# Row maxima 16 heads ahead of the scores, q and k projected from two-part operands, and a new order of the other work

## The chip, the cores and the metric

The kernel runs on one core of one Trainium2 chip. The metric is the device time of one execution in microseconds; lower is better. TensorE (PE) does the matmuls, VectorE (DVE), ScalarE (ACT) and GpSimd (POOL) do elementwise work, and SyncE (SP) issues most transfers. Each follows its own list of instructions and waits on semaphores.

## The reference, cut to what matters

```
x = x + attention(layernorm(x))       # x: 8 batches x 256 tokens x 128
        q, k = xn @ Wq.T + bq, xn @ Wk.T + bk ; v likewise     # 16 heads of 8
        q, k = q*cos + swap_pairs(q)*sin, ...                  # rotary
        softmax(q k^T / sqrt(8)) v  ->  @ Wo.T + bo
x = x + experts(layernorm(x))
        top 2 of 8 experts for each token, 384 places per expert
        place of a token = how many earlier (token, choice) pairs chose that expert
        relu(xe @ w1 + b1) @ w2 + b2, summed with the gates
```

## The kernel before, in words

The attention phase is a software pipeline over **steps** (`STEPS`, line 53, from -2 to 9). Each step has 16 heads, and every engine's program is the same double loop over step `s` and head `h`, with `if h == ...` lines that place the other work (TensorE from line 519, ACT from 726, DVE from 924; POOL once a step from 1100 and SP from 313). Work placed at head h comes behind that head's own instruction on that engine. `at(s, head, last)` (line 229) gives another place in step 8, and `live(b)` tells whether a batch exists.

The softmax needs the row maxima before the exponentials, so each score matrix is computed twice. `max_scores` (403, matmul at 405) computes it `LEAD` = 18 heads ahead, and `reduce` on DVE (827, at 832) takes the maxima. POOL's `split_max` (1057) splits the maxima of eight heads (a half) into two parts, TensorE turns them (`max_transpose`, 387), ACT copies them to `mT` (`copy_max`, 649), and SP moves them into two extra rows of the q operand (`move_max`, 300). Then `scores` (398, matmul at 400) gives scores less maxima, and ACT's `probs` (642, at 647) takes the exponential. `attend` (408) issues the two tiles of both. Even batches lie on partitions 0 to 63 of a `QK` tile, odd ones on 64 to 127 (`head_rows`, 217). Maxima go to three PSUM banks, scores to two.

q and k are projected by `project_qk`, and for the rotary's swapped columns by `project_swapped` (366 to 375, matmul at 368; plain fp32, for which the trace has two instructions each). In the steps both write `psB`, which is also the target of `project_v` and of the turned maxima. DVE's `rotate_qk` and `rotate_swapped` (810, at 815) multiply by cosine and sine, POOL's `split_rope` (242 to 254) adds them and splits the sum into two fp32r parts, and SP's `move` (284) places parts in the `QK` tile with six transfers. For an fp32r matmul the trace has one instruction.

Behind the scores of batch s come, over the next two steps: `values` in four parts (428), `o_transpose`, `normalise` (842), `on_transpose`, `project_out`, `copy_x1` (696, the residual sum), `norm2_stats` (852), POOL's `deviation2` (1036), `shift_norm2` (836), `norm2` on ACT (676), `xn2_transpose` (470), `router`, `choose` (862), `exp_gap`, `positions` (483), `place` (876), `second_rows` (700), and POOL's `dispatch` (1046): four scatters (line 1052) of a batch's rows to the experts' places in `rows`. The scatters wait for `place` and for `second_rows`. The experts start when the last scatter has landed. `blank_rows` (1090) fills `rows` and the spare part of the output beforehand. `spin` (354) issues filler matmuls (line 356), among them 12 at head 6 of step 8 (line 524).

Ahead of the steps, batches 0 and 1 are projected, and POOL computes the inverse deviations of batches 4 to 7 (`deviation1(4, BATCHES - 1)`, line 1086), for which DVE waits at head 1 of step -1 (line 930).

Of the kernel before, what the change touches and what calls it, by code (L numbers as in the profile page):

```python
# [36 lines left out]
LEAD = HEADS + 2  # L37
# [15 lines left out]
STEPS = range(-2, BATCHES + 2)  # L53
# [12 lines left out]
def build(nc, x, wts, cst, bo, w1, b1, w2, b2, out, rows):  # L66
# [4 lines left out]
    with ctx:  # L71
# [33 lines left out]
        xT = sb("xT", [128, BATCHES, T])  # L105
        rot1 = sb("rot1", [128, 2, T])
# [69 lines left out]
        stats1_ok, rstd1_ok, shift1_ok, xn1_ok = (sem(n) for n in ("stats1_ok", "rstd1_ok", "shift1_ok", "xn1_ok"))  # L176
        xT_ps, xT_ok, qk_ps, qs_ps, qk_ev, qs_ev = (
# [173 lines left out]
        def _(pe):  # L351
# [14 lines left out]
            def project(b, ps, cols, done):  # L366
                for n, c in enumerate(cols):
                    i = mm(ps[:, T * n:T * n + T], W[:, c:c + 128], xT[:, b], start=True, stop=True)  # L368
                i.then_inc(done, 1)

            def project_qk(b):
                project(b, psB, (W_Q, W_K), qk_ps)
# [146 lines left out]
            for s in STEPS:  # L519
                for h in range(HEADS):  # L520
# [16 lines left out]
                    if s == 0 and h == 0:  # L537
                        pe.wait_ge(xT_ok, 5)
                        pe.wait_ge(attn_bias_ok, 1)
                        pe.wait_ge(before_ok, 1)  # L540
                    if h == at(s, 1, 0) and live(s - 1):
                        values(s - 1, 3)
                    if h == at(s, 1, 0) and live(s - 2):
                        xn2_transpose(s - 2)
                    if h == 2 and live(s):
                        max_transpose(1, s)
# [4 lines left out]
                    if h == 5 and live(s - 2):  # L551
                        positions(s - 2)
                    if h == 5 and live(s):
                        values(s, 0)
                    if h == 7 and live(s + 1):
                        max_transpose(0, s + 1)
                    if h == at(s, 8, 1) and live(s - 1):
                        o_transpose(s - 1)
                    if h == 10 and live(s):
                        values(s, 1)  # L560
                    if h == at(s, 10, 2) and live(s - 1):
                        on_transpose(s - 1)
                    if h == at(s, 12, 4) and live(s - 1):
                        project_out(s - 1)
                    if h == 13 and s >= -1 and live(s + 3):
# [4 lines left out]
                    if h == 13 and live(s):  # L570
                        values(s, 2)
                    if h == 15 and s >= -1 and live(s + 3):
                        pe.wait_ge(qk_ev, s + 4)
                        project_swapped(s + 3, psB)
# [59 lines left out]
        def _(act):  # L634
# [91 lines left out]
            for s in STEPS:  # L726
                for h in range(HEADS):
                    if live(s):
                        probs(s, h)
                    if h == 1 and live(s - 2):  # L730
# [3 lines left out]
                    if h == at(s, 3, 1) and live(s - 1):  # L734
                        copy_o(s - 1)
                    if h == 3 and live(s - 2):
                        exp_gap(s - 2)
                    if h == 4 and live(s - 2):
                        second_rows(s - 2)
                    if h == 4 and live(s + 1):  # L740
                        copy_v(s + 1)
# [448 lines left out]
```

## Time and profile before

| | us |
|---|---|
| median of 3 runs | 255.86 (255.49 to 256.22) |
| the profiled execution | 255.07 |
| its span | 253.2 |
| prologue and step -1, to the first scores | 0 to 35.5 |
| steps 0 to 7 | 35.5 to 168.3 |
| last routing and scatters | 168.3 to 190.4 |
| experts and merging | 190.4 to 253.2 |

The profile is of one execution. Its page has the busy time of each engine, and the trace gives single instructions in order of time. Matmuls are pipelined, so the start of the next instruction tells more than the length of one. In brackets behind an instruction stands how long its engine had been idle and what ended that; several like instructions in a row are merged ("x13"). TensorE had a mean granted clock of 0.98 of full speed.

### The profile page before, as it was taken

What the parts mean: (1) busy time and instruction counts of PE and PEld (TensorE: products, weight loads), DVE (VectorE), ACT (ScalarE), POOL (GpSimd) and SP (SyncE); (2) the same over time, 40 slices, a digit from 0 to 9 for tenths busy, and PEclk for the clock granted to TensorE, in tenths of its full rate; (3) what the DMA queues carried; (4) which work ended last, traced back from release to release, by engine and by line L of the source; (5) the groups of instructions that cost most, each with busy time, mean ns of one, the idle gap of its engine ahead of it and who ended that gap; (6) DMA issues with size and microseconds to landing.
All of it is one profiled execution on the core that took longest, in us unless ns stands there. A gap on an engine that the chain in (4) does not pass through costs nothing.

```text
span 253.2 us, 5310 instructions
## 1 busy us (share of the span) xinstructions
PE 228.4 (90%) x1856; PEld 153.9 (61%) x1856; DVE 172.5 (68%) x491; ACT 128.5 (51%) x273; POOL 122.8 (48%) x200
## 2 busy tenths in 40 slices
PE   7899996999999999999999999989788999999224
PEld 2465554556666666667666665545334999999123
DVE  4888786788898998998988953114411787877233
ACT  7234466576686785875778877652201422332001
POOL 6675655060547646555563370631761366557500
PEclk9999999999999999999999999999999999999957
DMA  7334017605427138049160043100007211101187
GB/s 222 82 101 148 6 72 252 175 7 166 129 61 228 55 104 234 7 132 287 28 205 29 16 118 88 35 3 0 9 0 194 63 41 44 41 31 54 44 287 210
DMA packets 28203, 25.38 MB, mean 100 GB/s; under 512 B 3427, under 2 KB 23545, under 8 KB 28176
## 3 DMA queue, kind: packets, MB, share of 16 engines
q1 hardware_dynamic: 23984, 18.07, 24.6%
q0 software_dynamic: 2240, 4.97, 5.7%
q10 hardware_dynamic: 1952, 1.99, 2.5%
q8 instruction: 15, 0.25, 0.4%
q14 instruction: 12, 0.10, 0.1%
HBM read 10.36 MB, written 8.64 MB: 75 GB/s over the span
## 4 chain that ended last, share of the span: by engine, by line
PE 77%; DMA 8%; issue 4%; POOL 3%; ACT 3%; DVE 2%; SPq 1%; POOLq 1%; DVEq 0%
PE bank L400 18%; PE bank L437 12%; PE bank L618 8%; PE bank L368 6%; PE bank L356 5%; PE bank L405 5%; PE bank L600 2%; PE bank L604 2%; PE bank L601 2%; PE bank L466 2%; DMA QK<-mT 2%; PE bank L451 2%; POOL rows L1052 2%; DMA P<-pairs 2%; PE bank L383 2%
## 5 line engine op out<-in xcount | busy, mean ns | idle before, releaser
L832 DVE TENSOR_REDUCE negmax<-bank 128x2 f32<-128x512 f32 x128 | 83.1, 685 | 10.6 <-PE bank L405 9.6
L647 ACT ACTIVATE P<-bank 128x512 f32<-128x512 f32 x128 | 72.1, 594 | 26.7 <-PE bank L400 24.8
L400 PE MATMUL bank<-QK 64*128 64x256 f32 x256 | 56.8, 315 | 3.9 <-ACT P L647 1.9
L405 PE MATMUL bank<-QK 62*128 62x256 f32 x256 | 56.7, 314 | 0.0
L400 PEld LDWEIGHTS bank<-QK 64*128 64x128 f32 x256 | 37.0, 185 | 24.9 <-issue 14.5
L1052 POOL DMA_INDIRECT rows<-pay,dest x32 | 32.2, 1008 | 23.1 <-DVE pay L898 15.3
L356 PE MATMUL bank<-idle 128*128 128x512 bf16 (+1 forms) x138 | 38.5, 390 | 2.4 <-DMA rows<-pay,dest 1.3
L405 PEld LDWEIGHTS bank<-QK 62*128 62x128 f32 x256 | 37.1, 185 | 4.8 <-issue 2.7
L437 PE MATMUL bank<-P,VA 128*32 128x256 f32 x512 | 34.3, 385 | 0.7 <-ACT P L647 0.7
L1134 POOL DMA_INDIRECT pairs<-P,token x24 | 23.4, 975 | 16.8 <-DVE P L994 10.9
L356 PEld LDWEIGHTS bank<-idle 128*128 128x128 bf16 x138 | 13.7, 102 | 17.3 <-issue 5.0
L618 PE MATMUL bank<-w2s,P 128*128 128x128 f32 x192 | 23.0, 275 | 0.0
L618 PEld LDWEIGHTS bank<-w2s,P 128*128 128x128 f32 x192 | 22.2, 192 | 0.2 <-DVE P L972 0.2
L768 ACT ACTIVATE P<-bank,b1s 128x384 f32<-128x384 f32 x16 | 9.3, 582 | 23.9 <-PE bank L604 23.9
L437 PEld LDWEIGHTS bank<-P,VA 128*32 128x32 f32 x512 | 13.3, 109 | 10.9 <-ACT P L647 2.6
L368 PE MATMUL bank<-xT,W 128*128 128x256 f32 x64 | 17.6, 402 | 0.3 <-ACT xT L657 0.3
L1061 POOL TENSOR_SCALAR mparts<-negmax 128x16 fp32r<-128x16 f32 x16 | 3.3, 205 | 29.6 <-DVE negmax L832 29.5
L815 DVE SCALAR_TENSOR_TENSOR rot<-bank,W,C 128x256 f32<-128x256 f32 x32 | 13.9, 477 | 4.0 <-PE bank L368 4.0
L1021 POOL TENSOR_SCALAR rstd<-mv 128x2 f32<-128x2 f32 (+2 forms) x11 | 2.1, 195 | 25.3 <-DVE mv L859 21.7
L246 POOL TENSOR_TENSOR rope<-rot 128x512 f32<-128x512 f32 x7 | 9.0, 1281 | 9.1 <-DVE rot L815 9.1
L368 PEld LDWEIGHTS bank<-xT,W 128*128 128x128 f32 x64 | 11.0, 189 | 3.7 <-ACT xT L657 1.2
L972 DVE TENSOR_SCALAR P<-bank,b1s 128x384 f32<-128x384 f32 x16 | 9.9, 616 | 4.5 <-PE bank L604 4.4
(124 smaller groups left out, 341.1 us busy)
## 6 DMA issues: line engine op xcount, KB each, us to landing
QK<-parts SPq DMA_DIRECT2D x48, 128.0 KB
w1s<-w SPq DMA_DIRECT2D x8, 256.0 KB, 4.5
w2s<-w SPq DMA_DIRECT2D x8, 256.0 KB, 5.0
pairs<-blank SPq DMA_DIRECT2D x4, 512.0 KB, 4.4
rows<-blank POOLq DMA_DIRECT2D x2, 780.0 KB, 5.1
QK<-rows SPq DMA_DIRECT2D x8, 195.0 KB, 3.8
xin<-x SPq DMA_DIRECT2D x8, 128.0 KB, 4.2
P<-pairs SPq DMA_DIRECT2D x4, 256.0 KB, 5.1
```

Of the source, the lines that this page charges most:

```text
L356: mm(ps[:, 0:cols], idle[:, 0:128], idle[:, 0:cols], start=True, stop=True)
L368: i = mm(ps[:, T * n:T * n + T], W[:, c:c + 128], xT[:, b], start=True, stop=True)
L400: return mm(score_ps[h % 2][:, T * t:T * t + T], q[head_rows(b), h, 1, 128 * t:128 * t + 128], q[head_rows(b), h, 0, :], start=True, stop= ...
L405: return mm(max_bank(b * HEADS + h)[:, T * t:T * t + T], q[used, h, 0, 128 * t:128 * t + 128], q[used, h, 1, :], start=True, stop=True)
L437: i = mm(pv_ps[32 * j:32 * j + 32, T * grp:T * grp + T], VA[:, b % 2, c + 32 * j:c + 32 * j + 32], P[:, (4 * n + j) % 8, T * t:T * t + T], ...
L618: last = mm(ye[:, 128 * t:128 * t + 128], hT[:, c, 128 * t:128 * t + 128], w2s[:, e, c], start=(c == 0), stop=(c == CHUNKS - 1))
L647: fn(P[:, h % 8], score_ps[h % 2][:], ACT.Exp, scale=float(HD) ** -0.5).then_inc(prob_ok, 1)
L815: i = V.scalar_tensor_tensor(out=into[:, n], in0=ps[:, T * n:T * n + T], scalar=W[:, W_BIAS + first + n:W_BIAS + first + n + 1], in1=C[:, ...
L832: V.tensor_reduce(negmax[:, h // HALF, :, h % HALF], max_bank(g)[:].rearrange("p (t k) -> p t k", t=TILES), axis=AX.X, op=ALU.max, negate= ...
L972: V.tensor_scalar(hT[:, c], bank[c][:, 0:CAPACITY], b1s[:, e, c:c + 1], 0.0, ALU.add, ALU.max).then_inc(hV_ok, 1)
L1052: G.indirect_dma_start(out=rows, out_offset=bass.IndirectOffsetOnAxis(ap=dest[:, p, t, c:c + 1], axis=0), in_=pay[:, p, c, t], in_offset=N ...
L1134: G.indirect_dma_start(out=pairs, out_offset=bass.IndirectOffsetOnAxis(ap=token[:, e, t:t + 1], axis=0), in_=yg[:, e % 2, t], in_offset=No ...
```

## The change

`LEAD` becomes 16 and the steps begin at -1, so that the maxima taken beside the scores of batch s are always those of batch s+1, the same head. All other work of a step gets new places. q and k of batches 2 to 7 are projected from two fp32r parts of x and of the weights, three matmuls for each result; POOL makes the parts (`split_weights` once, `split_x` for each batch). `project_swapped(s+2)` comes at head 1 of step s, where before `project_swapped(s+3)` came at head 15. `norm2(s-2)` comes at head 0 instead of `norm2(s-1)` at head 15, but for the last two batches. The blank rows are sent at the end of POOL's step 0 and not in step -1.

```diff
-LEAD = HEADS + 2
+LEAD = HEADS
 W_Q, W_K, W_QS, W_KS, W_V, W_O, W_R = 0, 128, 256, 384, 512, 640, 768
...
-STEPS = range(-2, BATCHES + 2)
+STEPS = range(-1, BATCHES + 2)
 class Count:
...
+        wparts = sb("wparts", [128, 2, W_V], fp32r)
+        xparts = sb("xparts", [128, 2, 2, T], fp32r)
         rot1 = sb("rot1", [128, 2, T])
...
+        whi_ok, wparts_ok, xhi_ok, xparts_ok = (sem(n) for n in ("whi_ok", "wparts_ok", "xhi_ok", "xparts_ok"))
...
             def project(b, ps, cols, done):
-                    i = mm(ps[:, T * n:T * n + T], W[:, c:c + 128], xT[:, b], start=True, stop=True)
+                    y = ps[:, T * n:T * n + T]
+                    if b < 2:
+                        i = mm(y, W[:, c:c + 128], xT[:, b], start=True, stop=True)
+                    else:
+                        mm(y, wparts[:, 0, c:c + 128], xparts[:, b % 2, 0], start=True, stop=False)
+                        mm(y, wparts[:, 1, c:c + 128], xparts[:, b % 2, 0], start=False, stop=False)
+                        i = mm(y, wparts[:, 0, c:c + 128], xparts[:, b % 2, 1], start=False, stop=True)
                 i.then_inc(done, 1)
             def project_qk(b):
+                if b >= 2:
+                    pe.wait_ge(wparts_ok, 1)
+                    pe.wait_ge(xparts_ok, b - 1)
                 project(b, psB, (W_Q, W_K), qk_ps)
             def project_swapped(b, ps):
...
+                    if h == 1 and s >= 0 and live(s + 2):
+                        pe.wait_ge(qk_ev, s + 3)
+                        project_swapped(s + 2, psB)
                         values(s - 1, 3)
-                    if h == 2 and live(s):
+                    if h == 3 and live(s):
                         max_transpose(1, s)
-                    if h == 5 and live(s - 2):
+                    if h == 6 and live(s - 2):
                         positions(s - 2)
-                    if h == 5 and live(s):
+                    if h == 6 and live(s):
                         values(s, 0)
-                    if h == 7 and live(s + 1):
-                        max_transpose(0, s + 1)
                         o_transpose(s - 1)
-                    if h == 10 and live(s):
+                    if h == 8 and live(s):
                         values(s, 1)
+                    if h == (8 if s < 0 else 10) and live(s + 1):
+                        max_transpose(0, s + 1)
                         project_out(s - 1)
-                    if h == 13 and s >= -1 and live(s + 3):
+                    if h == 14 and live(s + 3):
                         pe.wait_ge(mT_ok, 2 * (s + 1) + 1)
-                    if h == 13 and live(s):
+                    if h == 15 and live(s):
                         values(s, 2)
-                    if h == 15 and s >= -1 and live(s + 3):
-                        pe.wait_ge(qk_ev, s + 4)
-                        project_swapped(s + 3, psB)
             pe.wait_ge(prob_ok, BATCHES * HEADS)
...
+                    if h == 0 and live(s - 2) and s < BATCHES:
+                        norm2(s - 2)
                         copy_xn2(s - 2)
-                    if h == at(s, 3, 1) and live(s - 1):
+                    if h == at(s, 4, 1) and live(s - 1):
                         copy_o(s - 1)
-                    if h == 3 and live(s - 2):
-                        exp_gap(s - 2)
-                    if h == 4 and live(s - 2):
-                        second_rows(s - 2)
                         copy_v(s + 1)
+                    if h == 4 and live(s - 2):
+                        exp_gap(s - 2)
                         norm1(6)
-                    if h == 8 and live(s + 1):
+                    if h == 6 and live(s - 2):
+                        second_rows(s - 2)
+                    if h == at(s, 10, 2) and live(s - 1):
+                        copy_on(s - 1)
+                    if h == (8 if s < 0 else 10) and live(s + 1):
                         copy_max(0, s + 1)
-                    if h == at(s, 10, 2) and live(s - 1):
-                        copy_on(s - 1)
-                    if h == at(s, 11, 2) and live(s - 1):
+                    if h == at(s, 12, 2) and live(s - 1):
                         copy_x1(s - 1)
-                    if h == at(s, 15, 5) and live(s - 1):
+                    if s >= BATCHES - 1 and h == at(s, 15, 5) and live(s - 1):
                         norm2(s - 1)
...
+                    if h == 0 and s >= 0 and live(s + 2):
+                        rotate_swapped(s + 2, psB)
                         choose(s - 2)
...
-                    if h == 12 and s >= -1 and live(s + 3):
+                    if h == 14 and live(s + 3):
                         rotate_qk(s + 3)
-                    if h == at(s, 14, 5) and live(s - 1):
+                    if h == at(s, 15, 5) and live(s - 1):
                         shift_norm2(s - 1)
-                    if h == 15 and s >= -1 and live(s + 3):
-                        rotate_swapped(s + 3, psB)
             def split_w1(e):
...
+            def split_weights():
+                pool.wait_ge(wqk_in, 16)
+                G.tensor_scalar(wparts[:, 0], W[:, 0:W_V], 1.0, 0.0, ALU.mult, ALU.add).then_inc(whi_ok, 1)
+                pool.wait_ge(whi_ok, 1)
+                G.tensor_tensor(wparts[:, 1], W[:, 0:W_V], wparts[:, 0].bitcast(fp32), ALU.subtract
+                                ).then_inc(wparts_ok, 1)
+            def split_x(b):
+                p = b % 2
+                pool.wait_ge(xT_ok, 2 + b // 2)
+                atleast(pool, qs_ps, b - 1)
+                G.tensor_scalar(xparts[:, p, 0], xT[:, b], 1.0, 0.0, ALU.mult, ALU.add).then_inc(xhi_ok, 1)
+                pool.wait_ge(xhi_ok, b - 1)
+                G.tensor_tensor(xparts[:, p, 1], xT[:, b], xparts[:, p, 0].bitcast(fp32), ALU.subtract
+                                ).then_inc(xparts_ok, 1)
             set_queries(0, 0).then_inc(q_set[0], 1)
...
+            split_weights()
             split_rope(pool, G, 1)
+            split_x(2)
             deviation1(4, BATCHES - 1)
...
             for s in STEPS:
+                if live(s + 1):
+                    split_max(s + 1, 0)
+                if s == -1:
+                    set_queries(1, 1).then_inc(q_set[1], 1)
+                    G.memset(QK[1][:, 0:HALF, 1].bitcast(fp32), 1.0).then_inc(k_set[1], 1)
                     dispatch(s - 2)
+                if live(s):
+                    add_residual(s)
                     split_max(s + 1, 1)
-                if s == -1:
-                    blank_rows()
-                if live(s):
-                    add_residual(s)
+                if live(s + 4):
+                    split_x(s + 4)
                     split_rope(pool, G, s + 3)
-                if live(s + 2):
-                    split_max(s + 2, 0)
-                if s == -2:
-                    set_queries(1, 1).then_inc(q_set[1], 1)
-                    G.memset(QK[1][:, 0:HALF, 1].bitcast(fp32), 1.0).then_inc(k_set[1], 1)
+                if s == 0:
+                    blank_rows()
             pool.wait_ge(pairs_set, 16 * 4)
```

## Rows read from the trace of the kernel before

**Rows 1.** The page, part 1: busy us, share of the span, instructions.

```profile
PE 228.4 (90%) x1856; PEld 153.9 (61%) x1856; DVE 172.5 (68%) x491; ACT 128.5 (51%) x273; POOL 122.8 (48%) x200
```

**Rows 2.** Stretches of steps 1, 3, 5, 6, 7: length, busy of each engine.

```profile
51.53:67.64 16.11, 15.93 (x160) 10.29 (x160) 13.46 (x27) 10.94 (x23) 5.97 (x12) 1.00 0.40 118
...
84.95:102.26 17.31, 17.13 (x173) 11.28 (x172) 15.45 (x47) 12.35 (x28) 9.95 (x16) 1.00 0.43 124
...
119.58:135.20 15.62, 15.30 (x168) 10.18 (x168) 13.90 (x45) 11.89 (x27) 8.96 (x14) 1.00 0.37 110
135.20:150.90 15.70, 14.98 (x162) 9.57 (x160) 12.78 (x41) 12.38 (x29) 6.89 (x14) 1.00 0.19 54
150.90:168.30 17.40, 17.40 (x140) 9.96 (x139) 3.82 (x26) 11.39 (x24) 6.24 (x12) 1.00 0.15 45
```

**Rows 3.** TensorE in order of time, end of step 1: start, us.

```profile
65.42 0.38 PE L400 MATMUL bank<-QK 64*128 64x256 f32 x1
...
66.58 1.13 PE L368 MATMUL bank<-xT,W 128*128 128x256 f32 x4
67.64 0.38 PE L400 MATMUL bank<-QK 64*128 64x256 f32 x1
...
68.30 1.07 PE L437 MATMUL bank<-P,VA 128*32 128x256 f32 x16
```

**Rows 4.** TensorE in order of time, first expert: 384 columns.

```profile
195.02 0.33 PE L600 MATMUL bank<-QK 128*128 128x384 f32 x1
...
196.43 0.34 PE L604 MATMUL bank<-QK 128*128 128x384 f32 x1
```

**Rows 5.** POOL and DVE in order of time, prologue.

```profile
17.10 0.62 POOL L251 TENSOR_SCALAR parts<-rope 128x512 fp32r<-128x512 f32 x1
...
17.81 1.27 POOL L253 TENSOR_TENSOR parts<-rope,parts 128x512 fp32r<-128x512 f32 x1
...
19.45 1.66 POOL L1022 TENSOR_TENSOR rstd<-rstd,minus_half 128x8 f32<-128x8 f32 x1
...
21.93 0.16 DVE L807 SCALAR_TENSOR_TENSOR shift<-mv,rstd 128x8 f32<-128x8 f32 x1
```

**Rows 6.** DVE and POOL in order of time, end of step 2.

```profile
84.13 0.49 DVE L839 SCALAR_TENSOR_TENSOR shift<-mv,rstd 128x2 f32<-128x2 f32 x1
...
83.87 0.73 POOL L1033 TENSOR_TENSOR xbias<-xin,attn_bias 128x256 f32<-128x256 f32 x1
```

**Rows 7.** POOL in order of time, step 3.

```profile
98.94 0.19 POOL L1021 TENSOR_SCALAR rstd<-mv 128x2 f32<-128x2 f32 x1 [0.88 <-DVE mv L859]
```

**Rows 8.** TensorE in order of time, the first scores.

```profile
35.48 0.38 PE L400 MATMUL bank<-QK 64*128 64x256 f32 x1
```

**Rows 9.** The chain that ended last, in step 0.

```profile
38.07 4.89 DMA QK<-mT
43.01 0.38 PE bank L400
```

**Rows 10.** The page, part 6: KB each, median us to landing.

```profile
rows<-blank POOLq DMA_DIRECT2D x2, 780.0 KB, 5.1
...
C<-cst ACTq DMA_DIRECT2D x1, 64.0 KB, 2.3
```

**Rows 11.** The tail, step 8, in order of time.

```profile
175.16 2.96 PE L356 MATMUL bank<-idle 128*128 128x512 bf16 x13
...
175.53 0.41 ACT L702 ACTIVATE pay<-pay 128x256 f32<-128x256 f32 x1
...
176.26 0.14 DVE L882 TENSOR_TENSOR hit<-onehot,bank 128x16 f32<-128x16 bf16 x1
...
177.98 0.88 ACT L679 ACTIVATE pay<-xin,shift,rstd 128x128 f32<-128x128 f32 x2 [2.04 <-DVE shift L839]
178.67 1.07 POOL L1052 DMA_INDIRECT rows<-pay,dest  x1 [0.80 <-DVE pay L898]
...
188.26 0.97 POOL L1052 DMA_INDIRECT rows<-pay,dest  x1 [0.30 <-issue]
```

## The prediction

> **What bounds the kernel now.** I first read the busy shares [rows 1]: TensorE is busy for 90% of the span, DVE for 68%. That is an average over stages, so next come the stretches of one step each [rows 2]. Step 3, from 84.95 to 102.26, lasts 17.31 us with TensorE busy for 17.13 and DVE for 15.45; steps 2 and 4 are its copies. In steps 5 and 7 TensorE is again full, or nearly so. So in the attention phase TensorE sets the pace with DVE some 1.9 us behind it. Then I read TensorE in order of time across the end of a step, where two things stand out [rows 3]. Heads 14 and 15 take 65.42 to 66.58, 1.16 us for two heads; heads 0 and 1 of the next step take 67.64 to 68.30, 0.66 us for the same eight matmuls. The maxima of heads 14 and 15 belong to batch s+2, which lies in the same half of the partitions as the scores' batch s, and so they run one after the other; in all other heads batch s+1 lies in the other half, and both start together. And each q/k projection takes 1.06 us (66.58 to 67.64).
>
> **The steady steps.** The maxima are now always of batch s+1. (a) Heads 14 and 15 cost 0.66 in place of 1.16: −0.50 a step. (b) A projection of two results becomes six one-pass matmuls of 256 columns. The nearest rows are the one-pass matmuls of 384 columns on all 128 rows: eight intervals from 195.02 to 196.43, 0.176 each [rows 4]; the serial 256-column ones of heads 14 and 15 come at some 0.13 apiece with eight in 1.16 and their fill. I take 0.123, 6 × 0.123 + 0.10 to fill = 0.84; the bounds are 0.74 (no fill) and 6 × 0.176 + 0.10 = 1.16, a loss. I lean to the low end because the width is 256. Two calls a step: −0.44. (c) Each time other work comes in, the array refills. The other work now stands after heads 1, 3, 4, 6, 8, 10, 12, 14 and 15. Head 13, alone, took 0.44 (62.93 to 63.37); heads 0 and 1 took 0.66, so a head right behind another adds about 0.22. There were 10 such runs beside heads 14 and 15, now 8 in all with those; with the 0.2 us gap that vanishes after the first max transpose, I make it −0.67. Sum: 17.31 − 1.61 = **15.7 us**. Step 1 has no router or positions but the same three savings. Steps 1 to 4: −6.4.
>
> Is DVE able to follow? It needs 15.45 [rows 2] in 15.7. I walked one step through from these durations: DVE finishes `rotate_qk` 0.4 us into the next step, the swapped rotation, issued after head 1, 2.6 us into it, and TensorE wants that bank again at 3.5, so no head waits. What is left is under 1 us of slack. DVE's idle time now, 1.9 a step, is handshakes, such as the wait for the copied x1 before its statistics; now x1 is copied after the exponential of head 12 and the projection comes two heads later, so I expect those to remain but be caught up before TensorE needs them. ACT has 12 us of work and fits.
>
> **POOL.** Each step gains `split_x`, 256 columns twice: in rows of 512 columns the two kinds cost 0.62 and 1.27 [rows 5], and the residual add of 256 columns 0.73 [rows 6], so 0.4 + 0.73 plus a semaphore, 1.25 us. It stands before `split_rope` and delays it to end about 6.3 us into a step; the six moves then go out until 10.8 and are due at 15.7. That is hidden. The more important part is the order: `split_max(s+1, 0)` stands first now and waits for the maximum of head 7, so the four scatters start about 1.4 us later than place() allows and end after the statistics. Before, POOL had to wait for those, 0.88 us idle [rows 7]; now they wait for POOL. rstd2 comes at about 16.4, shift_norm2 is just in time. norm2 has moved to head 0, its reader stands after head 1. In steps with a swapped projection and values in between, that is hidden.
>
> A DVE operation that took 0.16 at 21.93 [rows 5] took 0.49 beginning at 84.13 and ending as the POOL add of 83.87 did [rows 6]. So POOL work can hold up DVE, and it grows; that is part of the first rival. The Trainium skill says (SBUF — State Buffer, section "Who interferes with whom") that a DVE instruction with two SBUF inputs and a GpSimd instruction that reads SBUF exclude each other for the whole instruction. The trace agrees in this one case. By that rule the subtraction of `split_x`, estimated at 0.73 us, could cost DVE as much in a step, 2.9 us over four; it would also leave the reduces and rotations, which have at most one SBUF input and are what runs beside `split_x`, untouched, so I add nothing for it.
>
> **Prologue.** The first max matmul stays where it is. Two fewer heads at 0.75 apiece would save 1.5, and the swapped projection 1.06. Against it: `deviation1(4, 7)` sits behind `split_weights` (0.62 + 1.27 + gaps = 2.0) and `split_x(2)` (1.25). Its power ran 19.45 to 21.11; now it ends near 22.9. DVE's shift operation, at 21.93 [rows 5], is now due after two reduces (20.5) and waits till 22.9. All reduces behind it wait too, and by my count the scores begin at 34.85 instead of 35.48 [rows 8]: −0.6. Step 0: the maxima rows of half 1 were issued at 38.07 and took 4.89 us to land; head 8 waited for them until 43.01 [rows 9]. At that time the blank rows went out, three large transfers. Without them I take 2.3 us, which is what a lone 64 KB transfer took [rows 10]; the other bound is the 4.89. The transpose itself must wait now for the swapped rotation (37.3), so the copy's move goes out at 38.25, lands at 40.6, and head 8, also held by its maxima, starts at 41.1: −1.9. From there to step 1 took 8.5 us (to 51.53, [rows 2]); with the swapped projection gone to step 1, the cheaper first one, and the exponentials as the bound, I get 7.05: −1.5. At the start of step 1 that makes **−3.4** (the 0.6 is in it). The blank rows go now beside the moves of batch 3 in step 1, due 8 us later: 0, or up to 1 us if they delay the maxima rows.
>
> **Steps 5 to 7.** Step 5 lost both projections before; now it keeps one swapped (0.84), saves (a) and (c), and gets a wait for the exponentials: 15.2 against 15.4. Step 6 has all 16 maxima now (they ride beside the scores), no projection, and waits 0.6 for norm2(4), for there is no swapped projection to cover it: −0.6. In step 7 the transposition of xn2(5) stands behind norm2(5), which POOL releases 2.1 us into the step: TensorE is full of fillers in that step (17.40 of 17.40, [rows 2]) and I count +0.9.
>
> **The tail.** positions(6) moved from head 5 to head 6, and in step 8 head 6 begins with 12 filler matmuls, which now come ahead of it: 13 of them took 2.96 with the drain of the last, so some 0.215 each, 2.6 us [rows 11]. place(6), at 176.26 before, starts at 177.9 and ends 1.45 later; shift and norm2(7) (177.98) go with it. Further, `second_rows(6)`, 0.41 us at 175.53, is now behind norm2(7) on ACT and ends at 180.7; the scatter waits for it. The first scatter came at 178.67, 0.8 after what released it: now 181.5. The eight run at 1.28 each: the last starts at 190.6 in place of 188.26. **+2.3**, fully on the path, as the experts wait for the last scatter.
>
> **Sum.** −3.4 − 6.4 − 0.2 − 0.6 + 0.9 + 2.3 = −7.4. The profiled execution took 255.07 (span 253.2); 247.7. The median of the runs is 0.8 above it: **248.5 us**.
>
> **Rivals.**
> 1. *DVE becomes the bound.* For: 15.45 us of work and 1.9 of handshake stalls in 17.31; the 0.33 lost at 84.13. Against: its buffers leave it up to three heads behind. If 1 us of stalls stays, a step takes 16.5: four steps × 0.8 = +3.2, 251.7 us. If all stay, steps 1 to 4 gain nothing: 254.9, which is no change.
> 2. *The maxima rows arrive late.* Place: `move_max(1, s)`, issued 4.3 us into a step and needed at 7.75 by head 8; before, more than 4 us were left. If every landing took the 4.89 of step 0, each of 8 steps would stall 1.45: +11.6, 260.1, slower than before. It decides from a landing of some 4.4 us on (7.4 / 8 over the 3.45). Against: the queues are nearly idle at that point of a step.
> 3. *Projections don't get cheaper*, weight loads being the limit: 11 calls in TensorE-bound steps at 1.16: +3.5, 252.
> 4. *The tail costs nothing*, the scatters being bound elsewhere: 246.2.
>
> **Chances.** Forecast (247 to 250) 0.50; rival 1 in part 0.25, in full 0.04; rival 2 0.05; rival 3 0.08; rival 4 0.08. Range 245.5 to 252.8: it takes in rivals 3, 4 and the part of 1. About 0.3%, 0.8 us, is what a measurement can tell. Faster 0.91, same 0.04, slower 0.05.
>
> **What would show it.** In steps 2 to 4 the period should be 15.7 with DVE's idle under 0.5; a period over 16.2 with DVE full is rival 1; TensorE waiting for the DMA of mT before head 8 is rival 2; six projection matmuls over more than 1 us is rival 3. DVE should idle 2.3 us near 20.5 before the shift operation; the scores of head 8 in step 0 should start near 41; the tail should show place(6) after the fillers, `second_rows` after norm2(7), and scatters back to back. If the first scatter follows place(6) as closely as before, the tail step is wrong.

## The result, and the profile after

The kernel became slower: 263.78 us (262.0 to 265.94), against 255.98 us for the kernel before on the same chip, ten runs of each. The ratio is 1.0297 (95% interval 1.0247 to 1.0347). The forecast was 248.5. The ratios here and below leave out executions that were disturbed beyond the others of the same kernel. The profiled execution took 261.93 us with a span of 260.1, so it stands 1.85 under the median, and its span is 6.9 us over the 253.2 of before.

The page of the kernel after, parts 1 and 2 (TensorE, the granted clock and the DMA share in 40 slices of 6.5 us):

```profile
PE 230.3 (89%) x1878; PEld 157.5 (61%) x1878; DVE 170.7 (66%) x491; ACT 127.1 (49%) x273; POOL 130.7 (50%) x214
...
PE   6998899899559999999998999999599999999325
...
PEclk9999657999968999999999999999779999999957
DMA  7333000436661452816835031300004401111187
```

TensorE holds the same share as in [rows 1], and by that line alone nothing has happened. The PEclk line shows what did: the granted clock falls in slices 5 to 7, in slice 12, and in slices 29 and 30. The fall in slice 12 comes with the two slices (11 and 12) in which TensorE is busy for only half the time. Those in slices 5 to 7 have no such sign beside them.

To place the 6.9 us I took the transposition of xn2 (the matmul `bank<-C,pay`, near the start of each step) as a mark that both kernels have; its starts are in the same rows of TensorE in order of time.

| stretch, between marks | before | after | difference | forecast |
|---|---|---|---|---|
| start to first scores | 35.48 | 38.50 | +3.0 | −0.6 |
| first scores to xn2(0), step 2 | 33.82 | 40.36 | +6.5 | −4.4, or up to 1 less |
| to xn2(3): three periods | 51.95 | 48.67 | −3.3 | −4.8 |
| to xn2(4), xn2(5) | 15.61, 15.75 | 15.78, 15.15 | −0.4 | −0.8 |
| to xn2(6) | 17.48 | 16.60 | −0.9 | +0.9 |
| to the last scatter | 18.17 | 20.40 | +2.2 | +2.3 |
| to the end of the span | 64.9 | 64.6 | −0.3 | 0 |

The forecast's sum fell in the first two lines, which hold +9.5 where −5.0 stood. The rest came out at −2.7, near its −2.4.

**The prologue.** First DVE, then TensorE in order of time, kernel after (start, us, what, idle time before it and its releaser):

```profile
19.37 1.26 DVE L847 TENSOR_REDUCE negmax<-bank 128x2 f32<-128x512 f32 x2
22.51 0.17 DVE L822 SCALAR_TENSOR_TENSOR shift<-mv,rstd 128x8 f32<-128x8 f32 x1 [1.88 <-POOL rstd L1037]
```

```profile
23.34 0.50 PE L418 MATMUL bank<-QK 62*128 62x256 f32 x2 [0.74 <-DVE negmax L847]
...
27.11 0.39 PE L407 MATMUL bank<-C,mparts 128*16 128x128 f32 x2 [1.02 <-POOL mparts L1077]
```

DVE waits for the power, as foreseen (1.88, forecast 2.3). TensorE, which before had no wait over 0.4 us between 20 and 30, now has two, 0.74 and 1.02. What follows is in the stretches of the same kernel (length; busy time of PE, PEld, DVE, ACT, POOL; granted clock; DMA share; GB/s):

```profile
20.00:24.00 4.00, 3.25 (x16) 1.74 (x15) 2.12 (x6) 1.29 (x4) 3.61 (x3) 1.00 0.49 149
24.00:28.00 4.00, 2.98 (x14) 1.57 (x13) 3.06 (x6) 2.54 (x7) 1.36 (x3) 1.00 0.15 50
28.00:30.00 2.00, 2.00 (x10) 1.09 (x8) 0.70 (x2) 0.60 (x1) 2.00 (x2) 0.63 0.06 16
30.00:42.00 12.00, 12.00 (x47) 8.19 (x46) 6.46 (x12) 4.24 (x8) 2.07 (x5) 0.50 0.00 0
42.00:44.00 2.00, 1.81 (x16) 1.09 (x14) 2.00 (x5) 1.84 (x5) 1.63 (x2) 0.95 0.00 0
...
74.00:78.00 4.00, 3.74 (x26) 2.83 (x30) 1.59 (x4) 1.84 (x4) 0.00 (x0) 0.50 0.38 112
```

From about 28.5 to 42 the granted clock is 0.50, the lower of TensorE's two levels (1.2 GHz in place of 2.4). TensorE is "busy" all that time, with 47 records in 12 us. The kernel before has a clock of 1.00 and 81 records in the same 12 us.

**The end of step 1.** SP and POOL in order of time, then TensorE, kernel after:

```profile
45.71 4.13 SPq L299 DMA_DIRECT2D QK<-parts  x6
...
59.56 8.23 SPq L299 DMA_DIRECT2D QK<-parts  x6
67.84 1.82 SPq L307 DMA_DIRECT2D QK<-mT  x1
```

```profile
59.48 1.83 POOL L1126 DMA_DIRECT2D rows<-blank  x2
...
69.60 0.19 POOL L1036 TENSOR_SCALAR rstd<-mv 128x2 f32<-128x2 f32 x1 [7.00 <-DMA rows<-blank]
```

```profile
74.26 0.58 PE L413 MATMUL bank<-QK 64*128 64x256 f32 x1 [5.74 <-DMA QK<-mT]
```

And the chain that ended last, in that stretch:

```profile
67.84 6.38 DMA QK<-mT
74.22 0.04 issue
74.26 0.58 PE bank L413
```

POOL issues the blank rows at 59.48, SP starts its six moves at 59.56, and these take 8.23 us instead of the 4.13 that they took a step earlier. The maxima rows of half 0 stand behind them on SP, go out at 67.84 and land after 6.38. TensorE stands still for 5.74 and then has half the clock until about 79 (the 74 to 78 stretch above). POOL, too, stood 7.00 for the blank rows, as its `deviation2(0)` waits until they are there.

**A steady step** does what was foreseen. One period, and one projection, kernel after:

```profile
93.50:109.60 16.10, 15.96 (x178) 11.00 (x178) 14.94 (x47) 12.04 (x28) 11.19 (x19) 1.00 0.43 117
```

```profile
65.80 0.28 PE L413 MATMUL bank<-QK 64*128 64x256 f32 x1
65.80 0.28 PE L418 MATMUL bank<-QK 62*128 62x256 f32 x1
...
66.12 0.39 PE L376 MATMUL bank<-xparts,wparts 128*128 128x256 f32 x1
66.34 0.28 PE L377 MATMUL bank<-xparts,wparts 128*128 128x256 f32 x1
66.46 0.28 PE L378 MATMUL bank<-xparts,wparts 128*128 128x256 f32 x1
...
67.03 0.38 PE L413 MATMUL bank<-QK 64*128 64x256 f32 x1
```

Scores and maxima of head 15 start together, and the six matmuls take 66.12 to 67.03, 0.91, where a call took 1.06 in [rows 3]. The period is 16.1 to 16.3 in place of 17.31.

**The tail**, TensorE, ACT and POOL in order of time, answers to [rows 11]:

```profile
179.93 2.75 PE L360 MATMUL bank<-idle 128*128 128x512 bf16 x12
182.52 0.17 PE L500 MATMUL bank<-seen,every 128*128 128x8 bf16 x1
```

```profile
184.36 0.88 ACT L692 ACTIVATE pay<-xin,shift,rstd 128x128 f32<-128x128 f32 x2 [3.75 <-DVE shift L854]
185.15 0.40 ACT L715 ACTIVATE pay<-pay 128x256 f32<-128x256 f32 x1
```

```profile
186.40 1.07 POOL L1067 DMA_INDIRECT rows<-pay,dest  x1 [3.58 <-ACT pay L715]
...
195.46 0.97 POOL L1067 DMA_INDIRECT rows<-pay,dest  x1 [0.30 <-issue]
```

The twelve fillers come ahead of the positions, `second_rows` comes behind norm2(7), and POOL's first scatter waits for it. TensorE waits 2.19 us for norm2(7) here, and the granted clock is 0.50 from 186 to 192: this is the fall in slices 29 and 30 of the PEclk line. The scatters set the end of this stretch and go on without TensorE, and no run here prices that fall by itself.

### The profile page after: what moved, and what is told of

Read it like the earlier page. It is cut to its first block, busy times and chain, and to the rows that moved or that the text cites. A ratio compares the mean times of both kernels' runs of the same rounds, so it can differ in the third digit from the quotient of the medians.

```text
span 260.1 us, 5394 instructions
## 1 busy us (share of the span) xinstructions
PE 230.3 (89%) x1878; PEld 157.5 (61%) x1878; DVE 170.7 (66%) x491; ACT 127.1 (49%) x273; POOL 130.7 (50%) x214
## 4 chain that ended last, share of the span: by engine, by line
PE 61%; DMA 10%; POOL 9%; DVE 6%; issue 5%; SPq 4%; ACT 4%; POOLq 0%; DVEq 0%; ACTq 0%
PE bank L413 13%; PE bank L450 9%; PE bank L631 8%; PE bank L360 4%; DMA QK<-mT 4%; SPq L299 3%; PE bank L418 2%; PE bank L617 2%; PE bank L613 2%; DVE negmax L847 2%; POOL rows L1067 2%; PE bank L614 2%; PE bank L376 2%; DMA P<-pairs 2%; DMA xin<-x 1%
## 5 line engine op out<-in xcount | busy, mean ns | idle before, releaser
L847 DVE TENSOR_REDUCE negmax<-bank 128x2 f32<-128x512 f32 x128 | 81.8, 683 | 16.1 <-PE bank L418 16.0
L660 ACT ACTIVATE P<-bank 128x512 f32<-128x512 f32 x128 | 71.3, 591 | 37.6 <-PE bank L413 35.9
L413 PE MATMUL bank<-QK 64*128 64x256 f32 x256 | 54.1, 319 | 8.0 <-DMA QK<-mT 6.0
L418 PE MATMUL bank<-QK 62*128 62x256 f32 x256 | 55.5, 328 | 0.7 <-DVE negmax L847 0.7
L360 PE MATMUL bank<-idle 128*128 128x512 bf16 (+1 forms) x136 | 41.6, 422 | 1.2 <-DVE one L916 1.2
L450 PE MATMUL bank<-P,VA 128*32 128x256 f32 x512 | 34.9, 393 | 0.5 <-ACT P L660 0.5
L360 PEld LDWEIGHTS bank<-idle 128*128 128x128 bf16 x136 | 14.4, 107 | 17.5 <-issue 6.6
L450 PEld LDWEIGHTS bank<-P,VA 128*32 128x32 f32 x512 | 13.7, 111 | 10.3 <-ACT P L660 2.1
L685 ACT ACTIVATE P<-xin,shift,rstd 128x128 f32<-128x128 f32 x16 | 6.7, 483 | 10.4 <-DVE shift L822 10.4
L613 PE MATMUL bank<-QK 128*128 128x384 f32 x32 | 11.4, 358 | 0.1
```

The lines of the kernel that those rows point to most:

```text
L360: mm(ps[:, 0:cols], idle[:, 0:128], idle[:, 0:cols], start=True, stop=True)
L413: return mm(score_ps[h % 2][:, T * t:T * t + T], q[head_rows(b), h, 1, 128 * t:128 * t + 128], q[head_rows(b), h, 0, :], start=True, stop= ...
L418: return mm(max_bank(b * HEADS + h)[:, T * t:T * t + T], q[used, h, 0, 128 * t:128 * t + 128], q[used, h, 1, :], start=True, stop=True)
L450: i = mm(pv_ps[32 * j:32 * j + 32, T * grp:T * grp + T], VA[:, b % 2, c + 32 * j:c + 32 * j + 32], P[:, (4 * n + j) % 8, T * t:T * t + T], ...
L613: mm(h, w1p[:, j, 0, cols], xeT[:, j, 0], start=True, stop=False)
L660: fn(P[:, h % 8], score_ps[h % 2][:], ACT.Exp, scale=float(HD) ** -0.5).then_inc(prob_ok, 1)
```

## The experiments

Three theories stood at the start. **T1**: short idle times of TensorE in the prologue make the granted clock fall, and that costs far more than the idle times. **T2**: the blank rows in step 0 make step 1 stall. **T3**: the steady steps and the tail are what the prediction says. Their rivals are in the expectations.

Each run was measured beside the kernel before on its own chip, where that kernel's median was 254.71, 254.87 or 255.44 and not 255.98. So what an edit gives back is told here by the difference between its ratio and the 1.0297 of the change whole, times 255 us, and next to it by the difference between the spans of the two profiled executions.

### Where the blank rows go

*`e1_blank_step_m1`*: the change, but with the blank rows in step −1, where they were before.

```diff
+                if s == -1:
+                    blank_rows()
...
-                if s == 0:
-                    blank_rows()
```

> The changed kernel with the blank rows sent in step -1 again, as before the change. Theory (blank rows beside the six moves of batch 3 hold up SP's queue): the stall of 5.74 us at the start of step 2 and the half clock behind it (some 2.5 us) go; some of it comes back in step 0, where the maxima rows of half 1 now land late as before (0 to 2 us, more if the clock stays down). Time 255.5 to 258.5, that is 6 to 8 us below the changed kernel. Rival (the moves are late by themselves, since split_x delays split_rope): the stall at the start of step 2 stays over 3 us, and the time falls by under 3 us.

Measured: 260.29 us (257.67 to 261.39), ratio 1.0206 [1.0125, 1.0287]. By the ratios that is 2.3 less than the change whole (2.0 by the spans), which the intervals don't tell from nothing, and not the 6 or more expected. The stall of 5.74 is gone and SP's six moves of step 1 take 4.02 again. Two things eat most of the gain. In step 0 the maxima rows of half 1 took 4.86 to land, head 8 waited 1.87 for them, and the granted clock was 0.50 from 50 to 53. And the first scores slid to 39.72, with the clock at half from 26 on, where in the change whole it fell at about 28.5. TensorE and the chain of this kernel:

```profile
49.12 0.38 PE L413 MATMUL bank<-QK 64*128 64x256 f32 x1 [1.87 <-DMA QK<-mT]
```

```profile
44.22 4.86 DMA QK<-mT
```

That is the wait of [rows 9]: with the blank rows in the old place it is there again. `b2_before_blank_early` below shows that it goes with them in the kernel before, too.

*`e2_blank_prologue`*: the blank rows right before POOL's loop over the steps, after the prologue's work.

```diff
+            blank_rows()
             for s in STEPS:
...
-                if s == 0:
-                    blank_rows()
```

> Blank rows sent from POOL just ahead of its first step, near 24 us, where the DMA engines are idle. Theory: neither step 0 nor step 2 has a transfer beside it: 8 us less than the changed kernel, 254 to 256, and below e1_blank_step_m1 by 0 to 2. Rival (POOL's 2.6 us for issuing them delay split_max(0, 0) and so the prologue): the first scores begin 1 to 2 us later than at 38.5 and the gain is 6.

Measured: 255.53 us (255.18 to 259.37), ratio 1.0038 [1.0003, 1.0073]. By the ratios that is 6.6 less than the change whole (6.7 by the spans), somewhat short of the 8 expected. TensorE waits for no maxima rows for over 0.4 us, and step 1's moves on SP take 4.03. From the first scores to xn2(0) the trace is 8.5 shorter (31.85 for 40.36), which is the theory's figure; but the first scores stand at 40.59, 2.1 later, and that is the rival's sign. The clock of the prologue is not mended; it falls earlier (0.50 from 25 to 41). So T2 holds, and it and T1 are separate.

### Short idle times in the prologue

*`e3_fillers`*: the change, and nine filler matmuls in step −1, at the two waits. They compute nothing that is used and take away no wait of another engine.

```diff
+                    if s == -1 and h == 5:
+                        spin(bank[4], 4)
...
+                        if s < 0:
+                            spin(bank[4], 5)
```

> Nine filler matmuls more in step -1, 4 ahead of head 5's maxima and 5 ahead of the first transposition of maxima, where TensorE stood idle for 0.74 and 1.02 us. Theory (these idle times are what the granted clock fell after): the clock stays at full speed from 28 to 42, the first scores begin 2 to 3 us earlier than 38.5, the time falls by 2 to 3.5 us. Rival (the clock falls for another cause, or the half clock is hidden by DVE): the clock row still shows 0.5 near 30 to 40, and the time stays within 0.8 us.

Measured: 257.03 us (256.18 to 257.67), ratio 1.0102 [1.0082, 1.0122], by the ratios 5.0 less than the change whole (5.8 by the spans). I had expected 2 to 3.5. DVE, stretches and the PEclk line of this kernel:

```profile
22.56 0.17 DVE L826 SCALAR_TENSOR_TENSOR shift<-mv,rstd 128x8 f32<-128x8 f32 x1 [1.88 <-POOL rstd L1041]
```

```profile
24.00:28.00 4.00, 3.95 (x18) 1.98 (x18) 3.11 (x6) 2.58 (x8) 1.31 (x3) 1.00 0.16 52
28.00:40.00 12.00, 11.44 (x86) 7.69 (x89) 10.23 (x18) 7.88 (x16) 6.67 (x9) 1.00 0.01 3
```

```profile
PEclk9999999999779999999999999999589999999957
```

DVE waits 1.88 as before the edit, but the clock stays at 1.00 and the first scores are at 34.39, 4.1 sooner than in the change whole (forecast 34.85). The stall of step 1 is untouched (5.83), with its spell of half the clock behind it (slices 11 and 12). So what the prologue lost was not DVE's wait but the clock. T1 holds, for this fall of the clock. Of the 5.8 between the two profiles, 4.1 are there at the first scores; the mark of step 2, xn2(0), comes at 73.57 in place of 78.86, which is 5.3.

*`e4_pool_order`*: the power for batches 4 to 7 before the splits of the weights and x, so that the wait goes at its source.

```diff
-            split_weights()
...
-            split_x(2)
...
+            split_weights()
+            split_x(2)
```

> POOL's prologue reordered: deviation1 of batches 4 to 7 comes right behind split_rope(1) again, split_weights and split_x(2) after it and after the memset. Theory (the wait of DVE for this rstd, 1.88 us, makes the gap on TensorE, and that the fall of the clock): DVE's wait goes, the clock stays up, the first scores begin near 33.5 to 35, the time falls by 3 to 5 us. Rival (clock falls anyway): the wait goes but the scores begin at 36 to 38 and the time falls by under 2.

Measured: 261.14 us (257.2 to 264.33), ratio 1.0168 [1.0074, 1.0263]. The four executions lie too far apart to price the edit. In the profiled one, of 261.58, nothing is gained: DVE's wait only went from 1.88 to 1.15, TensorE still waited 0.98 for the split maxima, its granted clock still fell, and the first scores stand at 38.46 (38.50 in the change whole). But the execution of 257.2 had a mean granted clock of 0.956 and the others 0.915 to 0.939; `e3_fillers`, which keeps the clock in the prologue, has 0.949 to 0.960. So it may have kept the clock there, for which no trace was taken.

```profile
21.54 0.17 DVE L822 SCALAR_TENSOR_TENSOR shift<-mv,rstd 128x8 f32<-128x8 f32 x1 [1.15 <-POOL rstd L1037]
```

My expectation missed, as DVE's wait did not go. I had put the whole of it down to the splits in front of the power; they made 0.7 of it.

*`b1_before_less_fillers`*: the test of T1 on the other side. The kernel **before**, without six of its fillers (heads 3 to 8 of step −1). Nothing else is changed.

```diff
-                    if s < 0 and s * HEADS + h + LEAD >= 0:
+                    if s < 0 and s * HEADS + h + LEAD >= 0 and not (s == -1 and 3 <= h <= 8):
```

> The kernel before, without the six filler matmuls at heads 3 to 8 of step -1. The fillers compute nothing that is used, and DVE's reduces bound that stretch. Theory (TensorE's granted clock is lost to short idle times in the prologue, whatever the change): the clock falls to half for some 10 us somewhere between 24 and 42, and the time rises by 2 to 4 us. Rival (the fall needs something that only the changed kernel has): clock stays, time within 0.8 us.

Measured: 260.9 us (260.87 to 261.96), ratio 1.0206 [1.0134, 1.0279]: 5.5 us slower for less work, more than the 2 to 4 expected. TensorE in order of time, and stretches:

```profile
25.30 0.39 PE L394 MATMUL bank<-C,mparts 128*16 128x128 f32 x2 [0.89 <-POOL mparts L1062]
```

```profile
24.00:28.00 4.00, 3.11 (x12) 1.81 (x13) 2.95 (x6) 1.84 (x5) 3.17 (x4) 0.72 0.20 65
28.00:40.00 12.00, 12.00 (x32) 6.81 (x31) 5.13 (x9) 3.64 (x6) 2.56 (x5) 0.50 0.00 0
```

One idle time of 0.89 us, and the granted clock is 0.50 behind it, from 26 to 49. The first scores come at 40.82 instead of 35.48. None of the change is in this kernel, so neither the splits nor the new order is needed for the effect.

*`b2_before_blank_early`*: the kernel **before** with its blank rows ahead of POOL's loop. How much of its step 0 was theirs?

> The kernel before, with the blank rows sent ahead of POOL's first step, near 23 us. Theory (head 8 of step 0 waited for maxima rows that landed 4.89 us after their issue because of the blank rows): the rows land in under 3 us, head 8 starts at 41.2 and not at 43.0, and the time falls by 1 to 2 us. Rival (some of it is given back at once, since the exponentials bound that step): within 0.8 us.

Measured: 260.28 us as the median of four, but they span 252.84 to 260.82, and no ratio can be given. In its trace, of an execution of 260.69, the wait of [rows 9] is gone, and xn2(0) starts at 67.73, 1.6 sooner than before. Then the clock is at half from 155 to 171, in step 7, though no idle time over 0.4 us stands in the records ahead of it. As a time this run says nothing. That step 0 held 1.6 us of the blank rows' doing is what its trace shows, once.

### The tail

*`e5_tail`*: the change, with positions(6) and second_rows(6) of step 8 back where they were.

```diff
-                    if h == 6 and live(s - 2):
+                    if h == at(s, 6, 5) and live(s - 2):
                         positions(s - 2)
...
-                    if h == 6 and live(s - 2):
+                    if h == at(s, 6, 4) and live(s - 2):
```

> The changed kernel with the tail of step 8 as before: positions(6) at head 5 ahead of the 12 fillers, second_rows(6) at head 4 ahead of norm2(7). Theory (the two moves cost 2.2 us between xn2_transpose(6) and the last scatter, and TensorE's wait of 2.19 us there makes the clock fall to half): that stretch is 18.2 us again and not 20.4, and the time falls by 2 to 3 us. Rival (the eight scatters are bound by themselves): under 0.5 us.

Measured: 261.34 us (258.95 to 262.66), ratio 1.0236 [1.0135, 1.0337]. By the ratios that is 1.6 less than the change whole (1.7 by the spans), and the intervals don't tell it from nothing. The trace does: xn2(6) starts at 175.59 and the last scatter at 193.74, so the tail takes 18.15 (18.17 before, 20.40 in the change whole). Rival 4 of the prediction is out.

### All together

*`e6_fill_blank`*: the edits of `e3_fillers` and `e2_blank_prologue`.

> Fillers of e3 and the early blank rows of e2 together. Theory (two separate losses, both of them with a spell of half clock behind them): the gains of 6.7 and 8.2 us add up to about 14, so 249 to 251, below the kernel before by 4 to 5 us; granted clock 0.97 or more; first scores at 34.4. Rival (with the prologue faster, the blank rows meet the first maxima rows or the clock falls in another place): 252 to 256.

Measured: 249.49 us (249.14 to 254.31), ratio 0.9765 [0.9677, 0.9852], as expected. *`e7_fill_blank_tail`* adds `e5_tail` to it.

> e6 with the tail of e5. Theory: 2 to 2.5 us below e6, 247 to 248.5. Rival: the tail's cost is hidden once the clock stays up: within 0.5 us of e6.

Measured: 248.56 us (246.98 to 248.87), ratio 0.9715 [0.964, 0.9789]. This beats both kernels, by 7 and by 15 us. Against `e6_fill_blank`, though, it is 0.9 less and not the 2 to 2.5 expected. The tail itself takes 18.16 in place of 20.62, as expected, but a wait of 1.55 us for maxima rows has come in that `e6_fill_blank` does not have. The PEclk line of its page, this wait, and the stretches around it:

```profile
PEclk9999999999999999999999999999799999999957
```

```profile
97.53 0.38 PE L413 MATMUL bank<-QK 64*128 64x256 f32 x1 [1.55 <-DMA QK<-mT]
```

```profile
96.00:98.00 2.00, 0.47 (x8) 0.47 (x8) 0.82 (x3) 0.00 (x0) 1.75 (x6) 1.00 1.03 311
98.00:104.00 6.00, 5.63 (x61) 3.98 (x58) 5.06 (x15) 5.21 (x13) 4.45 (x6) 1.00 0.16 49
```

The maxima rows, 16 KB, were issued at 92.44 and took 5.05 to land, in a busy stretch of DMA (311 GB/s) and with no blank rows near. TensorE is idle for 1.55 us, and the granted clock stays at 1.00. So an idle time's own length does not settle whether the clock falls.

*`e8_plain_projection`*: `e7_fill_blank_tail` with all projections as before, and no split of x or the weights.

```diff
-                    if b < 2:
+                    if b < BATCHES:
```

> e7 with q and k of all batches projected in plain fp32 as before, no split of x or weights on POOL. Theory (a call of two results takes 0.91 in parts, 1.06 plain; 11 calls where TensorE is the bound): 1 to 2 us above e7. Rival (POOL's extra 1.25 us a step costs more than the matmuls gain): equal to e7 or up to 1 us below.

Measured: 250.23 us (249.45 to 250.95), ratio 0.979 [0.9721, 0.986]: +1.7, as expected. The trace spreads it otherwise than I did. The steady period is 16.95 or 16.96 in all three of its steps. `e7_fill_blank_tail` has 16.64 and 16.66 in the two without the wait of 1.55, so the projections in parts save 0.3 a step, which is twice the 0.15 between a call of 1.06 and one of 0.91. The rest of the way down to the 16.1 of the change whole is not theirs. In both kernels TensorE waits for DVE's `choose`, which `positions` needs:

```profile
69.61 0.18 PE L500 MATMUL bank<-seen,every 128*128 128x8 bf16 x1 [0.36 <-DVE onehot L890]
```

```profile
70.54 0.18 PE L497 MATMUL bank<-seen,every 128*128 128x8 bf16 x1 [0.36 <-DVE onehot L887]
```

In `e9_best_pool_order` a period with this wait takes 16.63 and the two without it 16.13 and 16.20. In the step to xn2(6) `e8_plain_projection` took 18.08 instead of 16.60, with a stretch of half the clock in it. So a saving of 0.3 in a steady step is shown; the size of the whole, 1.7, holds mixed causes.

*`e9_best_pool_order`*: `e7_fill_blank_tail` with the order of `e4_pool_order`.

> e7 (changed kernel with fillers, early blank rows and the old tail) with deviation1 of batches 4 to 7 ahead of split_weights and split_x(2). Theory (DVE's wait for it is 1.14 us and not 1.88, as in the two runs that had nothing of the split before it): first scores 0.3 to 0.7 us earlier, 247.8 to 248.5. Rival (the first maxima, now split later by POOL, give it back): equal to e7 or up to 1 us slower.

Measured: 248.81 us (247.85 to 254.1), ratio 0.9713 [0.9619, 0.9807], equal to `e7_fill_blank_tail`. The first transposition of maxima waits 1.52 for POOL, and the first scores come at 36.07 instead of 34.33:

```profile
28.92 0.39 PE L407 MATMUL bank<-C,mparts 128*16 128x128 f32 x2 [1.52 <-POOL mparts L1081]
```

That cost is still there at xn2(1), 84.28 against 82.37. It is then made up because this trace has no wait of 1.55 for maxima rows: xn2(3) stands at 116.61 against 116.76. So the new order is no gain by itself, and the two times are equal in part by luck. On the clock this trace shows more than on the order: TensorE is idle for 1.52 us in the prologue, and the granted clock stays at 1.00.

## Why the prediction was wrong, point by point

**The sign was wrong because of two steps**, neither of them a mis-sized saving.

1. *The prologue.* The step that failed is "DVE's shift operation ... waits till 22.9. All reduces behind it wait too, and by my count the scores begin at 34.85". The wait came (22.51), and the count was good: `e3_fillers` has 34.39. What the step lacked is the clock. It followed the wait down to TensorE and priced TensorE's idle time at its own length. TensorE then had idle times of 0.74 and 1.02 and about 13.7 us at half the clock. The prediction had no term for the clock at all, though taking two maxima and a projection out of the prologue left TensorE with less to do just there. `e3_fillers` prices it at 5.0 to 5.8, `b1_before_less_fillers` at 5.5 on the kernel before. The Trainium skill says (TensorE: Matmul & The Clock Gate, section "What's actually happening") that the clock is gated by how busy the engine has lately been. The traces agree in kind. In size they do not agree with the abstract rule of the same page of the Trainium skill (section "HAM oscillation — how this bites in real kernels"): that rule is about idle gaps longer than any in this prologue, and here 1.02, 0.89 or 0.74 us came before the fall. The measurement decides, and whoever goes by that rule alone would have passed this prologue as safe.
2. *The blank rows.* The step that failed is "The blank rows go now beside the moves of batch 3 in step 1, due 8 us later: 0, or up to 1 us". I asked whether the moves had time, not what the large transfers do to SP's issuing. The six moves took 8.23 instead of about 4, the maxima rows behind them on the same queue landed 6.38 after their issue, and TensorE lost 5.74 and then some clock: 8.5 between the first scores and xn2(0) by the trace of `e2_blank_prologue`. The row that should have warned me was in my own list: [rows 9], 4.89 to land beside the blank rows. I used it as a gain for step 0 and did not carry the price to where the rows went.

**Rival 2** (late maxima rows) had the right place in kind, but not its mechanism: it priced 1.45 in each of eight steps, from a slow landing alone. In fact one step of eight stalled (another by some 0.3), for a queue held up in front. Had I asked which single step it would strike, I would have found half 0, at the end of step 1.

**What held.** Heads 14 and 15 side by side: seen. A projection at 0.84: 0.91, within the bounds, and rival 3 (1.16) is out. The steady step of 15.7 was 16.1 to 16.3; TensorE is busy for 15.96 of 16.10, so that is no wait but TensorE's own work. 0.14 of the difference is the two projections. Another 0.22 is a miscount in (c): it names nine places for other work and counts eight runs of heads; TensorE in order of time has nine in the period of 16.10 shown above, and one more costs 0.22 by its own estimate. Rival 1 is out for this kernel: DVE has 1.16 idle in that period and TensorE does not wait for it. It is out by little, for in `e6_fill_blank` to `e9_best_pool_order` some steps wait for DVE's `choose` and are 0.5 longer. Step 5 with −0.2: +0.2. Step 6 with −0.6: −0.6. The tail with +2.3: +2.2, and 18.15 again, as before, when undone. *What missed without much harm*: the step to xn2(6), +0.9 forecast and −0.9 found. The fillers there are the same 14, taking 4.7 us in both; I counted a wait for norm2(5) that is not in the trace, and before, TensorE had lost 0.69 of that stretch to ACT's exponentials. From the first scores to xn2(0), `e6_fill_blank` with both troubles out gains 2.4, not 4.4; of the 2.0 that are missing, no run shows the cause.

The time of `e6_fill_blank`, which keeps the tail's cost, is close to the forecast: 249.49 against 248.5, or 6.0 below the kernel before by the ratio where 7.4 was forecast. That is luck in part. In its trace the stretch to xn2(0) gains 2.4 of 4.4 and the three steady periods 2.0 of 4.8, and the step to xn2(6) gives back 0.9 where it was to cost 0.9. The forecast was near the time of a kernel that this change is not.

## What to carry to other kernels

When an edit takes work out of a stretch in which TensorE is thinly fed, look for new idle times there, even of about a microsecond, and price the granted clock, not only the gap; a filler at the gap is the cheap test. A large transfer that is moved can keep its price: find every small transfer that is issued while it runs, the queue behind it, and the matmul at the end of that chain. And when an undone part brings back less than it cost, as `e1_blank_step_m1` did, look at what its old place had cost before.

## What I had not expected of the hardware

- Single idle times of 0.89 us (`b1_before_less_fillers`), or 0.74 in `e2_blank_prologue`, were followed by some 24 and 17 us at the lower clock level, while 1.55 us between two full steps (`e7_fill_blank_tail`) and 1.52 us in the prologue itself (`e9_best_pool_order`, with the fillers of `e3_fillers` ahead of it) were followed by none. What else decides stays open.
- At half the clock "busy" hides the loss: TensorE is shown busy for 12.00 of 12.00 us with 47 records, where the kernel before shows 10.91 and 81. The clock column has to be read beside the busy one.
- While POOL's queue sent the blank rows, issuing six transfers of 128 KB on SP took 8.23 us in place of 4.03, and one of 16 KB behind them took 6.38 to land; without the blank rows in that step (`e2_blank_prologue`) the six took 4.03 and TensorE waited for no rows. Blank rows are not the only cause of a late landing: in `e7_fill_blank_tail` the six took 5.51 and the one behind them 5.05, without any.
- The start of step 7 sits close to a fall of the clock: it came in `b2_before_blank_early` (0.50 in 156 to 160) and `e8_plain_projection` (0.50 in 154 to 156), and in the traces of none of the other eleven kernels, which have the same fillers there.
